# An attention and expert block on 8 cores: two groups' first scores in float32, second products group by group

**Profile.** How to read it: one execution, slowest core, us unless ns; L and a number is a source line. 1 busy time by engine, 2 the same in 40 slices (tenths; PEclk the granted TensorE clock), 3 DMA queues, 4 the chain that set the end, 5 groups by cost and what they waited for, 6 DMA issues and landing times.

```text
span 95.4 us, 1767 instructions; the slowest of 8 cores (93.2 to 95.4 us)
## 1 busy us (share of the span) xinstructions
PE 81.6 (86%) x563; PEld 45.9 (48%) x563; DVE 62.6 (66%) x247; ACT 42.4 (44%) x92; POOL 32.0 (34%) x65
## 2 busy tenths in 40 slices
PE   5936999799804987779999999999989999999970
PEld 2306445542703522424455444473548685697850
DVE  4688228789201999999999952003808958788860
ACT  4970248101110520546988975869654531234300
POOL 6750004012682060171778987053500032000000
PEclk9999999975555599999999999999999999999999
DMA  0989917816777710000000000000000000000201
GB/s 5 224 174 297 336 42 238 202 19 136 218 197 201 191 41 3 0 3 4 1 9 3 0 6 0 9 0 3 0 7 0 0 0 0 0 0 0 60 2 55
DMA packets 3705, 6.40 MB, mean 67 GB/s; under 512 B 560, under 2 KB 2736, under 8 KB 3696
## 3 DMA queue, kind: packets, MB, share of 16 engines
q1 hardware_dynamic: 3552, 6.08, 23.8%
q10 hardware_dynamic: 144, 0.20, 0.8%
HBM read 4.93 MB, written 1.31 MB: 65 GB/s over the span
## 4 chain that ended last, share of the span: by engine, by line
PE 56%; DVE 18%; DMA 15%; SPq 3%; issue 2%; ACT 2%; DVEq 0%
PE pv_bank L890 10%; PE s_bank L867 10%; DVE s_bank L660 10%; PE s_bank L954 8%; DMA q_stack<-q_scr 8%; PE s_bank L851 6%; DMA x_in<-x 4%; PE s_bank L815 3%; PE s_bank L991 3%; DMA k_scr<-k_parts 3%; SPq L325 3%; PE pv_bank L786 2%; PE pv_bank L926 2%; DVE row_max L660 2%; PE misc L903 2%
## 5 line engine op out<-in xcount | busy, mean ns | idle before, releaser
L660 DVE CUSTOM_DVE_ANT_0 s_bank<-s_bank,causal_row 128x128 f32<-128x128 f32 (+3 forms) x64 | 29.1, 524 | 7.5 <-PE s_bank L851 7.5
L512 ACT ACTIVATE probs<-s_bank 128x512 f32<-128x512 f32 x40 | 22.1, 594 | 10.9 <-PE s_bank L867 10.5
L851 PE MATMUL s_bank<-k_stack,q_stack 125*128 125x512 bf16 (+3 forms) x52 | 13.7, 340 | 6.0 <-DMA q_stack<-q_scr 4.0
L867 PE MATMUL s_bank<-q_stack,k_stack 128*128 128x256 bf16 (+1 forms) x96 | 15.2, 265 | 0.0
L890 PE MATMUL pv_bank<-probs,v_aug 128*32 128x256 f32 (+1 forms) x192 | 12.8, 353 | 0.0
L447 POOL TENSOR_SCALAR_AFFINE_SELECT probs<-probs 128x512 f32<-128x512 f32 x15 | 9.4, 636 | 6.2 <-ACT probs L512 6.1
L867 PEld LDWEIGHTS s_bank<-q_stack,k_stack 128*128 128x128 bf16 x96 | 7.2, 100 | 7.5 <-issue 6.0
L954 PE MATMUL s_bank<-h2T,ffn_sb 128*128 128x256 f32 x40 | 10.1, 387 | 0.0
L851 PEld LDWEIGHTS s_bank<-k_stack,q_stack 125*128 125x128 bf16 x52 | 4.6, 105 | 11.2 <-DVE row_max L660 5.8
L660 DVE DVE_READ_ACCUMULATOR2_ANT row_max<- 128x1 f32 x64 | 8.9, 139 | 0.0
L954 PEld LDWEIGHTS s_bank<-h2T,ffn_sb 128*128 128x128 f32 x40 | 7.0, 190 | 1.0 <-issue 0.2
(11 more groups left out here) (126 smaller groups left out, 110.3 us busy)
## 6 DMA issues: line engine op xcount, KB each, us to landing
k_stack<-k_scr SPq DMA_DIRECT2D x4, 288.0 KB
q_stack<-q_scr SPq DMA_DIRECT2D x4, 288.0 KB
ffn_sb<-ffn SPq DMA_DIRECT2D x1, 960.0 KB, 10.6
late_sb<-late SPq DMA_DIRECT2D x1, 773.0 KB, 8.0
k_scr<-k_parts SPq DMA_DIRECT2D x2, 256.0 KB, 3.1
q_scr<-q_parts SPq DMA_DIRECT2D x3, 128.0 KB, 2.6
qkv_sb<-qkv SPq DMA_DIRECT2D x1, 320.0 KB, 5.3
x_in<-x SPq DMA_DIRECT2D x2, 128.0 KB, 3.7
```

The source lines that it names most:

```text
L512: nc.scalar.activation(probs[:, 512 * n:512 * (n + 1)], s2_bank[n % S2_BANKS][:, :], ACT.Exp, scale=SCALE).then_inc(exp_done, 1)
L660: inst = nc.vector.tensor_tensor_reduce(out=src, in0=src, in1=causal_row[:, T - w:T], scale=1.0, scalar=MASKED, op0=ALU.add, op1=ALU.max, ...
L851: inst = nc.tensor.matmul(dst[:, at:at + w], q, k, start=True, stop=True)
L867: inst = nc.tensor.matmul(dst[:, at:at + P * nq], k_stack[:, hh, P * kt:P * (kt + 1)], q_stack[:, hh, P * qt:P * (qt + nq)], start=not mas ...
```

**Starting point.**

- time, median of 3 runs: 97.8 us (97.7 to 98.22)
- time of the profiled execution: 97.17 us
- its span, slowest core (all: 93.2 to 95.4): 95.4 us
- busy: PE, DVE, ACT, POOL: 81.6, 62.6, 42.4, 32.0 us
- chain that ended last: PE 56%, DVE 18%, DMA 15%
- reductions of first scores (L660): 64 in 29.1 us, 524 ns each
- bfloat16 first scores (L851): 52 in 13.7 us, 340 ns each
- float32 first scores (L851): 24 records in 6.4 us, 497 ns each

**Task.**

```python
# per core: x is 512 x 128; 16 heads of 8; 8 experts, 2 per token
h = layernorm(x) * (1 + ca) + sa                     # sa, ca, ga, sb, cb, gb from silu(c) @ wmod
q, k, v = (split_heads(h @ W + b) for W, b in ...)   # 16 heads of 8
att = softmax(where(causal, q @ k.T / sqrt(8), -inf))
y = (att @ v) @ Wo + bo
x = x + ga * (layernorm(y) * gamma + beta)
h = layernorm(x) * (1 + cb) + sb
coef = top_2(softmax(h @ router))
x = x + gb * (shared_ffn(h) + sum_e coef[e] * expert_e(h))
```

**Change tried.**

- Group 1 gets float32 q and k too (`k1`, `q1`, kept in a part of `probs` that is used later); all first scores of groups 0 and 1 are float32 units. A fourth bank serves the first half of them.
- Second products, maxima and value products go by `BLOCKS`: both halves of group 0, both of group 1, then the first halves of groups 2 and 3 and their second halves.
- A set of maxima is transposed in two pieces and sent by one transfer instead of two; those of group 0 are sent from ScalarE's queue. The stacks are fetched in the order 0, 2, 1, 3.
- Fillers (three matrix products each, four times) stand among the float32 units; four more warming products stand at the start and one more later, and the ten late fillers are gone. Gate and up products take other banks. The late weights are larger by `wk1` and `wq1`.

```diff
-UNITS_F32 = 8
 EARLY_UNITS = [(0, 2, [1]), (2, 2, [1]), (0, 4, [0])]
-S1_UNITS = ([(0, h, 1, [0, 1]) for h in range(GH)] + [(0, h, 1, [2]) for h in range(GH)]
-            + [(1, *unit) for unit in EARLY_UNITS] + [(0, h, 1, [3]) for h in range(GH)]
-            + [(g, *unit) for g in range(PAIR, G) for unit in EARLY_UNITS]
-            + [(g, h, 1, [qt]) for g in range(1, G) for qt in (2, 3) for h in range(GH)])
+EXACT = [(g, h, 1, qts) for g in range(PAIR) for qts in ([0, 1], [2], [3]) for h in range(GH)]
+S1_UNITS = (EXACT + [(g, *unit) for g in range(PAIR, G) for unit in EARLY_UNITS]
+            + [(g, h, 1, [qt]) for g in range(PAIR, G) for qt in (2, 3) for h in range(GH)])
+S1_BANKS, EXACT_BANKS, S2_BANKS = 3, 4, 2
+S1_BANK = [n % (EXACT_BANKS if n < len(EXACT) // 2 else S1_BANKS) for n in range(len(S1_UNITS))]
-S2_UNITS = [(g, half, pieces) for half in range(HALVES) for g in range(G) for pieces in S2_OF_HALF[half]]
+BLOCKS = [(0, 0), (0, 1), (1, 0), (1, 1), (2, 0), (3, 0), (2, 1), (3, 1)]
+S2_UNITS = [(g, half, pieces) for g, half in BLOCKS for pieces in S2_OF_HALF[half]]
+    "pe": ("warm.14 mods.0 xt warm.3 k q k0 q0 mods.1 gates s1.0 s1.1 s1.2 s1.3 k1 s1.4 s1.5 q1 s1.6 s1.7 max.0.0 v s1.8"
+           " s1.9 s1.10 fill.3.2 s1.11 s1.12 s1.13 fill.3.3 s1.14 fill.3.1 max.0.1 s1.15 s1.16 s1.17 s2.0 s2.1 fill.3.0"
+           " s1.18 s1.19 s2.2 max.1.0 s1.20 s1.21 s1.22 pv.0 s1.23 s1.24 s1.25 s2.3 s2.4 pv.1 s1.26 s2.5 max.1.1 s1.27 s2.6"
...
+           " s2.36 s2.37 s2.38 pv.20 pv.21 s2.39 x2t.0 pv.22 pv.23 gu.0.0 o.1.1 gu.0.1 lg.0 ot.1 y.1 gu.0.2 down.0.0 ct.0"
+           " gu.0.3 coef.0.0 gu.0.4 x2t.1 down.0.1 coef.0.1 down.0.2 lg.1 gu.1.0 gu.1.1 down.0.3 gu.1.2 down.0.4 gu.1.3"
+           " gu.1.4 ct.1 down.1.0 coef.1.0 coef.1.1 down.1.1 down.1.2 down.1.3 down.1.4"),
+    "sp": ("stack.0 stack.2 stack.1 stack.3 maxima.1.0 maxima.1.1 maxima.2.0 maxima.3.0 maxima.2.1 maxima.3.1 store.0"
+           " store.1"),
+        def send_maxima(queue, g, half):
+            queue.wait_ge(zeros_ready, 2 * G)
+            queue.wait_ge(misc_read, misc_turn("max", g, half))
+            queue.dma_start(q_stack[MAX_AT:P, GH * g:GH * (g + 1), cols(half)], max_rows[g][half][:, :]).then_inc(max_landed[G * half + g], 16)
...
             def fill(n):
-                pe.wait_ge(rest_ready["q"], 1)
+                pe.wait_ge(v_read, 1)
                 for _ in range(n):
-                    nc.tensor.matmul(q_bank[:, :], ones[:, :], ones[:, :].unsqueeze(1).to_broadcast([P, 512 // P, P]), start=True, stop=True)
+                    nc.tensor.matmul(v_bank[:, :], ones[:, :], ones[:, :].unsqueeze(1).to_broadcast([P, 512 // P, P]), start=True, stop=True)
...
             def turn_max(g, half):
-                nc.tensor.transpose(misc_bf[0:PARTS * GH * HT, 0:P], upper(row_max[g][half][:, :, :, :].rearrange("p t k h -> p (t k h)")),
-                                    ident_bf).then_inc(misc_written, 1)
+                for i in range(HT):
+                    inst = nc.tensor.transpose(misc_bf[0:PARTS * GH, P * i:P * (i + 1)], upper(row_max[g][half][:, i, :, :].rearrange("p k h -> p (k h)")),
+                                               ident_bf)
+                inst.then_inc(misc_written, 1)
...
-LATE = {"ident_bf": P // 2, "causal": P // 2, ...
+LATE = {"wk1": C, "wq1": C, "ident_bf": P // 2, "causal": P // 2, ...
```

More of the change, by code:

```diff
@@ L68, with select_at @@
               + [[(h, 3, 3, 1) for h in range(GH)]])
-S2_UNITS = [(g, half, pieces) for half in range(HALVES) for g in range(G) for pieces in S2_OF_HALF[half]]
+BLOCKS = [(0, 0), (0, 1), (1, 0), (1, 1), (2, 0), (3, 0), (2, 1), (3, 1)]
+S2_UNITS = [(g, half, pieces) for g, half in BLOCKS for pieces in S2_OF_HALF[half]]
 def s2_at(g, half, u):
[L74 to L85, removed]
+    return sum(len(S2_OF_HALF[b]) for _, b in BLOCKS[:BLOCKS.index((g, half))]) + u
+SELECTS = [(s2_at(g, half, u), n) for g, half in BLOCKS for u, n in (((0, 2), (2, 1)), ((4, 2), (6, 1)))[half]][:-1]
+def select_at(g, half, i):
+    n = 2 * BLOCKS.index((g, half)) + i
+    return n if n < len(SELECTS) else None
+PV_OF_HALF = ([(0, 0, 1, 0), (1, 1, 2, 1)], [(0, HT, 3, None), (1, HT, 3, None), (2, 2, 5, 0), (3, 3, 6, 1)])
+PV_UNITS = [(g, half, kt, qt, s2_at(g, half, u), None if i is None else select_at(g, half, i))
+            for g, half in BLOCKS for kt, qt, u, i in PV_OF_HALF[half]]
 MASKED_UNITS = len(S2_UNITS) - 1
-S1_BANKS, S2_BANKS = 3, 2
-FFN_BANKS = 3
+EXACT_AT = len(S2_UNITS) - 3
+GU_BANK = [0, 1, 0, 1, 0, 1, 2, 0, 1, 2]
 def piece_at(h, kt, qt):
@@ L165, in block_kernel @@
         y_bank, yg_bank = pv_bank, [pv_bank[0][:, HC:2 * HC], s2_bank[1][:, 0:HC]]
-        ffn_bank, route_bank, coef_bank, down_bank = s1_bank, pv_bank, pv_bank, s2_bank
+        scores_bank = s1_bank + [pv_bank[1]]
+        route_bank, coef_bank = pv_bank, pv_bank
+        down_bank = [s1_bank[2], s2_bank[1]]
         early_sb = sb("early_sb", [P, sum(EARLY.values())])
@@ L181, in block_kernel @@
         cond, ident, mod_w = (field(early_sb, EARLY, n) for n in ("cond", "ident", "mod"))
-        bq, bk, bq0, bk0 = (field(early_sb, EARLY, n) for n in ("bq", "bk", "bq0", "bk0"))
+        bq, bk, bq0, bk0, bq1, bk1 = (field(early_sb, EARLY, n) for n in ("bq", "bk", "bq0", "bk0", "bq1", "bk1"))
         wq, wk, wv, wq0, wk0 = (field(qkv_sb, QKV, n) for n in ("wq", "wk", "wv", "wq0", "wk0"))
-        gate_w, mod_w2, wo, w_router, gamma, beta, bo, bv, after = (
-            field(late_sb, LATE, n) for n in ("gate", "mod2", "wo", "router", "gamma", "beta", "bo", "bv", "after"))
+        wk1, wq1, gate_w, mod_w2, wo, w_router, gamma, beta, bo, bv, after = (
+            field(late_sb, LATE, n) for n in ("wk1", "wq1", "gate", "mod2", "wo", "router", "gamma", "beta", "bo", "bv", "after"))
         ident_bf, causal, pick = (field(late_sb, LATE, n).bitcast(BF16) for n in ("ident_bf", "causal", "pick"))
@@ L212, in block_kernel @@
         row_max = [[sb(f"row_max{g}_{i}", [P, HT, PARTS, GH]) for i in range(HALVES)] for g in range(G)]
-        max_rows = [[sb(f"max_rows{g}_{i}", [PARTS * GH * HT, P], BF16) for i in range(HALVES)] for g in range(G)]
+        max_rows = [[sb(f"max_rows{g}_{i}", [PARTS * GH, HC], BF16) for i in range(HALVES)] for g in range(G)]
         probs = sb("probs", [P, len(S2_UNITS) * 512])
@@ L228, in block_kernel @@
         tanh_g, silu_g = ([sb(f"{n}{i}", [P, HC]) for i in range(2)] for n in ("tanh_g", "silu_g"))
+        k1, q1 = (probs[:, T * (EXACT_AT + i):T * (EXACT_AT + i + 1)] for i in range(2))
+        q_spread, k_spread = [q0[:, :], q1], [k0[:, :], k1]
+        gu_bank = s1_bank[0:2] + s2_bank[0:1]
         hidden = probs[:, 0:MB * T].rearrange("p (m t) -> p m t", m=MB)
@@ L241, in block_kernel @@
         proj_made, k0_ready, q0_ready = sem("proj_made"), sem("k0_ready"), sem("q0_ready")
+        k1_ready, q1_ready = sem("k1_ready"), sem("q1_ready")
         part_ready = {a: sem(f"part_ready_{a}") for a in "kq"}
@@ L297, in weighed, with last_in_bank @@
             return 1 + max(n for n, unit in enumerate(PV_UNITS) if unit[:2] == (g, half))
+        def send_maxima(queue, g, half):
+            queue.wait_ge(zeros_ready, 2 * G)
+            queue.wait_ge(misc_read, misc_turn("max", g, half))
+            queue.dma_start(q_stack[MAX_AT:P, GH * g:GH * (g + 1), cols(half)], max_rows[g][half][:, :]).then_inc(max_landed[G * half + g], 16)
+        def last_in_bank(bank, n):
+            return max((m for m in range(n) if S1_BANK[m] == bank), default=None)
         @block.sync
@@ L327, in maxima, with store @@
             def maxima(g, half):
[L329 to L345, removed]
+                send_maxima(sp, g, half)
+            def store(half):
                 sp.wait_ge(out_ready, half + 1)
                 sp.dma_start(tok(out)[:, tiles(half), :], out_sb[:, tiles(half), :]).then_inc(stored, 16)
+            run = {"stack": stack, "maxima": maxima, "store": store}
+            for name, *numbers in steps("sp"):
+                run[name](*numbers)
             sp.wait_ge(stored, 16 * HALVES)
@@ L435, in split_max @@
                 z = row_max[g][half]
-                n = 2 * (G * half + g)
+                n = 2 * BLOCKS.index((g, half))
                 pool.wait_ge(s1_reduced, maxima_known(g, half))
@@ L488, in high, with project_1 @@
                 nc.scalar.activation(parts[:, 0, :], src[:, :], ACT.Identity, bias=bias).then_inc(part_ready[a], 1)
+            def project_1(a, dst, ready):
+                act.wait_ge(proj_made, 5 if a == "k" else 6)
+                src, bias = (k_bank, bk1) if a == "k" else (q_bank, bq1)
+                nc.scalar.activation(dst, src[:, :], ACT.Identity, bias=bias).then_inc(ready, 1)
             def mid(a, rest, parts):
@@ L507, in maxima @@
                 act.wait_ge(misc_written, misc_turn("max", g, half))
-                nc.scalar.activation(max_rows[g][half][:, :], misc_bf[0:PARTS * GH * HT, 0:P], ACT.Copy).then_inc(misc_read, 1)
```

(100 more changed lines are left out.)

**Forecast.** VectorE (idle 6.0 us, then pacing some 12 us) and TensorE were taken as the bounds; 2.0 + 3.1 - 2.8 - 0.6 + 0.5 = 2.2 us less, from 97.8 to 95.6 us, range 93.2 to 98.2.

**After the run.** The changed kernel takes 91.33 us (median of 4 runs, 90.89 to 91.65) against 97.75 us of the kernel before in the same comparison (97.38 to 98.22). The profiled execution took 91.59 us; its span is 89.9 us on the slowest core, 88.6 us on the fastest.

What follows compares the result with a forecast made beforehand.

Steps and rivals of the forecast that it cites:

- VectorE's 6.0 us of waiting would be filled: Before the bfloat16 stacks land: 20 row maxima moved ahead, some 10 us of VectorE work, fill its 6.0 us idle.
- The twelve new fillers lie before the landing, mostly in idle time: Before the stacks land: the new fillers and group 1's float32 projections fall mostly in idle time; no term in the sum.
- The float32 units cost TensorE 2.5 to 3 us behind the landing, the clock being at half: After the stacks land: float32 units running past that point, mixed with second products, cost TensorE 2.5 to 3 us.
- TensorE gains the 2.0 us in which it was idle: Between 30 and 45 us, where VectorE set the pace: TensorE loses its idle gaps, 2.0 us gained.
- The sum for this stretch: After the stacks land: 2.0 idle gaps, 3.1 bfloat16 first scores gained; 2.8 float32 units, 0.6 transposes of maxima lost (us).
- Eight more transposes, 0.6 us: On TensorE: eight more transposes of row maxima cost about 0.6 us.
- 0.5 us from the late fillers: Late on the chain: the ten old fillers go; part of their 2.4 us becomes a wait, 0.5 us gained.
- The way to the other side, about 99 us with the clock at half until 38 us: Half clock through all float32 units doubles TensorE's cost of these and fillers, some 4 us more; chance of slower 0.14.

**Why the forecast had the direction and missed the size.**

The main cause of the gain is a pair. The first scores of group 1 now run in float32 while VectorE would wait for the stacks, with the reordering that goes with them, and twelve filler products keep TensorE's clock at 2.4 GHz through them. Neither half gives anything alone. The stretch from the first product that needs a stack to the second normalisation shows it, as it is nearly the same on all cores of a run. With the old scores it takes 39.85 us when the clock is at half for its first part, and 39.64 us when fillers have held the clock; with the float32 scores it takes 40.1 to 41.1 us without fillers, and 36.1 to 36.5 us with them. In times: with the float32 scores and the reordering, but without the fillers, the kernel took 96.0 us; with only the new start it took 95.95 us; with everything it takes 91.3 us. So the pair is worth 4.7 of the 6.4 us; the new start, 1.5 us in a comparison of its own, is nearly all of the rest.

Point by point:

- *VectorE's 6.0 us of waiting would be filled.* Right: its longest wait for scores is now 1.2 us. But filling the wait was worth nothing by itself: with it filled and the fillers left out the kernel took 96.0 us, as with the new start alone.
- *The twelve new fillers lie before the landing, mostly in idle time.* They were given no price and no gain. This is the step that failed. Nine of them do lie before the landing and three behind it (0.65 us on the chain), but what counts is the clock: with them it is 1.00 in every window, and without them it falls near 26.6 us and stays at half until 43.7 us on the slowest core. Left out, they cost 4.7 us. The forecast saw the clock only as a risk. Its 95.6 us is close to the 96.0 us of the kernel without fillers, but not by its own sum: that kernel owes its gain to the new start, which the sum left out.
- *The float32 units cost TensorE 2.5 to 3 us behind the landing, the clock being at half.* The clock was taken from the kernel before (0.51 between 20 and 25 us) as if it belonged to float32 units. They measured 3.8 us at the full clock, and 6.0 us at half without the fillers, so the term was too small at either. This error made the forecast gain too large, not too small, and hid part of the miss.
- *TensorE gains the 2.0 us in which it was idle.* Right by the busy rows (0.26 us idle is left), but the wrong measure. VectorE held the chain for 10.8 us before and holds it for 3.3 us now, while TensorE counted as busy for most of that time, at a low density of work and partly at half clock. The Trainium skill says, in "Trainium Kernel Development and Optimization", Best Practices, that busy time of the matrix products is a poor measure of distance to the roofline. The trace agrees: from 35 to 40 us TensorE was busy for 5.00 us with 26 products in the kernel without fillers, and for 4.74 us with 54 products in the changed one.
- *The sum for this stretch.* Its four terms (2.0 + 3.1 - 2.8 - 0.6) give 1.7 us; measured were 3.7 us with the fillers, and a loss of 0.2 to 1.3 us without them.
- *The start.* It was not counted at all, and this step failed too. The diff moves the last fill of the key stack on VectorE behind the modulation of the input (h1T), moves ScalarE's tanh of the condition ahead of two fills, and adds five warming products. TensorE's wait of 2.56 us for the condition goes, the projections take 3.67 us instead of 4.91, and the first scores start 2.6 us earlier. Here too it is the clock that changes: before, it was recorded at 0.58 to 0.79 from 10 to 15 us on five cores, and with the new start it is 1.00 on all eight. Longer transfers of the stacks take part of the head start back: the first product that needs a stack starts 1.5 us earlier. In the kernel before, the new start alone gave a ratio of 0.983; taken out of the changed kernel it cost 4 to 5 us, with the first projections at half their rate, a wider spread of the cores, and in two of four runs a core that lost the clock again.
- *Eight more transposes, 0.6 us, and 0.5 us from the late fillers.* Small and about right: a pair of transposes takes 0.21 us on the chain where one took 0.16, about 0.4 us in all, and from the second normalisation to the end it is 25.3 us instead of 25.6, with a new wait of 1.1 us for VectorE inside. Neither was tested by itself.
- *The way to the other side, about 99 us with the clock at half until 38 us.* Its mechanism is real: without the fillers the clock stays at half until 43.7 us, and the time is 96.0 us. That it is not 99 fits with VectorE's work still moving into the wait, and with that kernel having no fillers to pay for at half clock; neither was tested by itself.

What part of the 3.7 us belongs to the float32 units and what to taking both halves of a group one after the other was not separated; no run had one without the other. Why a core loses the clock in the first projections and its neighbour does not stays open.

**What to carry to other kernels.**

Look at the granted clock before pricing work that is moved: a change that moves work and also changes what TensorE does meanwhile has to be priced at the clock it will have, and fillers in a diff are a term of the sum. A faster clock gave next to nothing here while another engine held the chain (0.2 us), and removing that engine's wait gave nothing while the work that filled it dropped the clock; together they gave 3.7 us. Try both together before dropping either. Read the diff from its first step on, and follow what a small reordering at the start does to the clock and to the first transfer. Compare a stretch between two marks on all cores, as well as whole spans: it told apart what came before the landing and what came behind it.

**What the runs showed of the hardware.**

- The clock fell while TensorE was fully busy. In the kernel before with the new start it goes from 1.00 to 0.50 near 18.4 us on the slowest core, with TensorE busy for all of 16 to 19 us, and for 0.70 of the microsecond ahead of that, on float32 products of 32 rows. In the changed kernel without fillers it falls near 26.6 us, behind such products and short waits (0.43 us busy from 25 to 26 us). The changed kernel has full-array float32 projections and full-array bfloat16 fillers between such products, and stays at 1.00. The Trainium skill, "TensorE: Matmul & The Clock Gate", Part 1, describes a gate with two levels, 1.2 and 2.4 GHz, where activity releases the lower one; these traces have the same two levels, granted clocks of 0.50 and 1.00, and in them a busy engine lost the higher one.
- Once down it did not come back at once: with the old scores and fillers that came too late, the granted clock was 0.50 in both windows from 20 to 30 us and 0.77 in the next, though TensorE computed fillers without a gap from 27.1 us on.
- The same kernel can hold the clock on four cores and lose it on the other four in one run (94.4 to 95.1 us against 102.0 to 102.6 us). Fillers that just suffice are a risk for the slowest core.
- The record seems to miss a half clock at times. In the kernel before, the first projections came 0.85 us apart and the later ones 0.43 us on the slowest core, while its granted clock was recorded as 1.00; five other cores had projections as slow with a recorded clock of 0.58 to 0.79 from 10 to 15 us. The distance between equal products is the better witness.
- The wait ahead of the projections does not alone decide their speed. In one run of the changed kernel with the old order, cores that had waited 0.36, 0.80 and 2.37 us computed them in 3.67 us, and one that had waited 1.36 us needed 5.23 us.
